# First attention of a two-layer vision tower: omega folded into the q and k weights on chip, biases by a row of ones, scores made by key row

### What is the reference?

```python
def _rfm_softmax(seq, omega, query):
    s = seq * float(d) ** (-0.25)
    s = jnp.einsum('bhld,fd->bhlf', s, omega)
    diag = jnp.sum(s, axis=-1, keepdims=True) / 2.0
    m = jnp.max(s, axis=-1, keepdims=True) if query else jnp.max(s, axis=(1, 3), keepdims=True)
    return float(F) ** (-0.5) * (jnp.exp(s - diag - m) + EPS)

c = jnp.einsum('ble,eo->blo', x, w_inp[0]) + b_inp
q, k, v = jnp.split(c, 3, axis=2)                  # then 12 heads of 16
qf, kf = _rfm_softmax(q, omega, True), _rfm_softmax(k, omega, False)
rhs = jnp.cumsum(kf[..., None, :] * vl[..., :, None], axis=0)     # over positions
a = jnp.einsum('lbhdf,lbhf->lbhd', rhs, qf)
denom = jnp.einsum('lbhf,lbhf->lbh', qf, jnp.cumsum(kf, axis=0))[..., None]
out = jnp.einsum('ble,eo->blo', heads_joined(a / (denom + EPS)), w_out[0]) + b_out
```

### What does the change do?

Five things are altered, all in the first attention.

1. **Omega into the weights.** The host no longer lays out `[q k]` weights by input row but by output row, with the bias as one more column (`wqkT0`). On chip, DVE scales omega's block diagonal and appends half the sum of each of its heads (`omega_bd`, 128 by 136); PE multiplies three blocks of the weights with it (L615) and ACT copies the result to `w_feat`: for each of 192 inputs and the bias row, 384 columns of exponents and 24 of half sums. The products of q and k then give exponents and half sums by token at once, tile by tile, with 408 columns (L695, L696).
2. **Biases by a row of ones.** `xn` gets a column of ones behind its 192 (POOL, at the start), which turns into row 64 of the tail; so the tail has 65 rows, and the doubled tail of the first layer norm goes. Values get their bias in the same way; their copy to `v_bd` moves from DVE to ACT.
3. **Epsilon** is added by ACT with the copy of the turned features; ACT's exponential writes `qk_pad` itself, and POOL's step goes.
4. **Scores by key row**: the roles of q and k in the score product are exchanged, with the loops in another order, so that the masked result is already what the value product wants; DVE's mask writes `probsT`, and the turns and copies of the probabilities go for this attention.
5. **Order and banks**: PE takes scores between the turns of the tiles; `turn_tokens(0)` uses banks 4 to 7; `x_rows` (the experts' gathered rows) becomes a tensor of its own, zeroed by POOL.

The diff, cut to its core:

```diff
@@ POOL
+            pool.memset(xn[:, :, D + 1:XW], 0.0).then_inc(pads_zeroed, 1)
+            pool.memset(xn[:, :, D:D + 1], 1.0).then_inc(pads_zeroed, 1)
+            pool.memset(x_rows[:, :, :], 0.0).then_inc(rows_zeroed, 1)
-                    for t in range(NT):
-                        pool.wait_ge(feat_exp, t + 1)
-                        pool.tensor_scalar(qk_pad[:, t, :, 0:HD], fexp[:, t], RFM_EPS, 1.0, ALU.add, ALU.mult).then_inc(qk_pad_ready, 1)
@@ ACT
+            act.wait_ge(w_feat_mm, 1)
+            for c, rows in ((0, slice(0, P)), (1, slice(0, DB + 1))):
+                w = ps[rows, 4 + c, 0:3 * (P + P // HD)].rearrange("p (b n) -> p b n", b=3)
+                act.copy(w_feat[rows, c, 0:2 * D].rearrange("p (b n) -> p b n", b=3), w[:, :, 0:P]).then_inc(w_feat_sb, 1)
+                act.copy(w_feat[rows, c, 2 * D:].rearrange("p (b n) -> p b n", b=3), w[:, :, P:]).then_inc(w_feat_sb, 1)
             turned_tokens(0)
-            for c in range(3):
-                act.wait_ge(qkT0_mm, c + 1)
-                act.activation(qkT0[:, c, :], ps[:, c, :], ACT.Identity, bias=bqk0[:, c:c + 1]).then_inc(qkT0_sb, 1)
...
+            def features_turned(t):
+                act.wait_ge(qk_padT_mm, t + 1)
+                bank = TURN_BANK[0][t]
+                act.activation(qk_padT[:, t].rearrange("p (b j) n -> p b (j n)", b=2), ps[:, bank:bank + 2, 0:HB * P], ACT.Identity,
+                               bias=const("rfm_eps")).then_inc(qk_padT_sb, 1)
...
+            features(0)
+            features(1)
+            values_out(0)
+            features_turned(0)
+            features(2)
+            features_turned(1)
+            features(3)
+            features_turned(2)
+            features_turned(3)
+            attention_out(0)
@@ PE
+            pe.wait_ge(attn0_dma, 16)
+            pe.wait_ge(omega_sb, 2)
+            for c, cols in ((0, slice(0, P)), (1, slice(P, D + 1))):
+                for b in range(3):
+                    last = nc.tensor.matmul(ps[0:cols.stop - cols.start, 4 + c, b * (P + P // HD):(b + 1) * (P + P // HD)],
+                                            wqkT0[:, b, cols], omega_bd[:, :], start=True, stop=True)
+            last.then_inc(w_feat_mm, 1)
...
+            def scores_by_key(t):
+                for j in range(HB):
+                    for b in range(IPT):
+                        for i in range(HG):
+                            rows, cols, half = slice(i * HPAD, i * HPAD + HD), slice(b * SEQ, (b + 1) * SEQ), slice(i % 2 * SEQ, (i % 2 + 1) * SEQ)
+                            last = nc.tensor.matmul(ps[half, 2 * t + i // 2, (j * IPT + b) * SEQ:(j * IPT + b + 1) * SEQ],
+                                                    qk_padT[rows, t, HB + j, cols], qk_padT[rows, t, j, cols], start=True, stop=True)
+                last.then_inc(scores_mm, 1)
+
+            def attention_0():
+                pe.wait_ge(w_feat_sb, 4)
+                rows = slice(0, DB + 1)
+                for t in range(NT):
+                    pe.wait_ge(xnT_sb, t + 1)
+                    nc.tensor.matmul(ps[:, t, 0:2 * D + 2 * H], xnT[:, 0, t * P:(t + 1) * P], w_feat[:, 0, :], start=True, stop=False)
+                    nc.tensor.matmul(ps[:, t, 0:2 * D + 2 * H], xnT[rows, 1, t * P:(t + 1) * P], w_feat[rows, 1, :], start=False, stop=True).then_inc(qk_mm, 1)
+                values_with_bias_row(wv0)
+                pe.wait_ge(qk_pad_ready, 1)
+                turn_heads(0, 0)
+                pe.wait_ge(qk_pad_ready, 2)
+                pe.wait_ge(v_sb, 4)
+                turn_heads(0, 1)
+                pe.wait_ge(qk_padT_sb, 1)
+                pe.wait_ge(feat_centred, 2)
+                scores_by_key(0)
+                pe.wait_ge(qk_pad_ready, 3)
+                turn_heads(0, 2)
+                pe.wait_ge(qk_pad_ready, 4)
+                pe.wait_ge(qk_padT_sb, 2)
+                turn_heads(0, 3)
+                scores_by_key(1)
...
+                scores_by_key(3)
+                for t in range(NT):
+                    pe.wait_ge(scores_read, t + 1)
...
@@ DVE
-                step(dve.tensor_reduce(fsum[:, t], s, X, ALU.add))
                 step(dve.tensor_reduce(foff[:, t, 0:H], s[:, 0:H], X, ALU.max))
                 after(step(dve.tensor_reduce(fmax[:, t], ps[:, t, D:2 * D], X, ALU.max)))
+                step(dve.tensor_tensor(foff[:, t, 0:H], foff[:, t, 0:H], half_sum[:, 0:H], ALU.add))
+                after(step(dve.tensor_scalar(foff[:, t, H:2 * H], half_sum[:, H:2 * H], fmax[:, t], None, ALU.add)))
...
+            for t in range(NT):
+                dve.wait_ge(scores_mm, t + 1)
+                dve.tensor_tensor(probsT[:, t].rearrange("p (g j) (b q) -> p g (j b) q", g=2, b=IPT),
+                                  ps[:, 2 * t:2 * t + 2, 0:HB * IPT * SEQ].rearrange("p g (m q) -> p g m q", q=SEQ),
+                                  const("causal").unsqueeze(1).unsqueeze(1).to_broadcast([P, 2, HB * IPT, SEQ]), ALU.mult).then_inc(scores_read, 1)
...
+PADS = 7
-TURN_BANK = ((4, 0, 4, 0), (4, 0, 2, 4))
+TURN_BANK = ((4, 6, 4, 6), (4, 0, 2, 4))
+TOKENS_BANK = ((4, 5, 6, 7), (1, 3, 5, 7))
```

More of the change, by code:

```diff
@@ L492, in turned_tokens @@
                     act.wait_ge(xnT_mm, r * NT + t + 1)
[L493 to L502 removed]
+                    act.copy(xnT[:, :, t * P:(t + 1) * P], ps[:, TOKENS_BANK[r > 0][t], 0:2 * P].rearrange("p (c n) -> p c n", c=2)).then_inc(xnT_sb, 1)
@@ new lines, in features_turned, with values_out @@
+            def features_turned(t):
[3 more added lines that the diff above has]
+                               bias=const("rfm_eps")).then_inc(qk_padT_sb, 1)
+            def values_out(a):
+                for g in range(2):
+                    act.wait_ge(v_mm, 2 * a + g + 1)
+                    for q in range(2):
+                        rows = slice(q * SEQ, (q + 1) * SEQ)
+                        act.copy(v_bd[rows, 4 * g:4 * g + 4, :, q * VW:q * VW + HD],
+                                 ps[rows, 6 + g, 0:2 * D].rearrange("p (b j d) -> p b j d", b=4, d=HD)).then_inc(v_sb, 1)
@@ L597, in values, with attention_out @@
                         for q in range(2):
-                            last = nc.tensor.matmul(dst(b, q), xnT[rows, 1, b * SEQ:(b + 1) * SEQ], w[rows, 1, q], start=False, stop=True, skip_group_check=True)
+                            last = nc.tensor.matmul(values_dst(b, q), xnT[rows, 1, b * SEQ:(b + 1) * SEQ], w[rows, 1, q], start=False, stop=True, skip_group_check=True)
                 last.then_inc(v_mm, 2)
+            def attention_out(a):
+                for t in range(NT):
+                    pe.wait_ge(att_ready, NT * a + t + 1)
+                    for c in range(2):
+                        last = nc.tensor.transpose(ps[:, 2 * t + 1, c * P:(c + 1) * P], att[:, t, c * P:(c + 1) * P], ident)
+                    last.then_inc(attT_mm, 1)
+                for t in range(NT):
+                    pe.wait_ge(attT_sb, NT * a + t + 1)
+                    for c in range(2):
+                        last = nc.tensor.matmul(ps[:, 2 * t, 0:D], attT[:, t, c, :], wo[a][:, c, :], start=(c == 0), stop=(c == 1))
+                    last.then_inc(proj_mm, 1)
@@ new lines, in attention_0 @@
+            def attention_0():
+                pe.wait_ge(w_feat_sb, 4)
+                rows = slice(0, DB + 1)
+                for t in range(NT):
+                    pe.wait_ge(xnT_sb, t + 1)
[16 more added lines that the diff above has]
+                scores_by_key(1)
+                pe.wait_ge(qk_padT_sb, 3)
+                scores_by_key(2)
+                pe.wait_ge(qk_padT_sb, 4)
+                scores_by_key(3)
+                for t in range(NT):
+                    pe.wait_ge(scores_read, t + 1)
+                    for b in range(IPT):
+                        for g in range(2):
+                            for j in range(HB):
+                                pair = 2 * j + g
+                                last = nc.tensor.matmul(ps[b * SEQ:(b + 1) * SEQ, 2 * t, pair * 2 * VW:(pair + 1) * 2 * VW],
+                                                        probsT[:, t, g * HB + j, b * SEQ:(b + 1) * SEQ], v_bd[:, IPT * t + b, pair, :], start=True, stop=True)
+                    last.then_inc(att_mm, 1)
+                attention_out(0)
```

171 lines of the change are left out of this document (83 added, 88 removed).

### Where does the old version spend its time?

How to read it: one execution, slowest core, us unless ns; L and a number is a source line. 1 busy time by engine, 2 the same in 40 slices (tenths; PEclk the granted TensorE clock), 3 DMA queues, 4 the chain that set the end, 5 groups by cost and what they waited for, 6 DMA issues and landing times.

```text
span 361.9 us, 7173 instructions
## 1 busy us (share of the span) xinstructions
PE 298.6 (83%) x2632; PEld 251.3 (69%) x2633; DVE 155.0 (43%) x456; ACT 104.7 (29%) x283; POOL 85.6 (24%) x95
## 2 busy tenths in 40 slices
PE   3868599535999999999999999993429669689994
PEld 3835499334999999999999999992315558535553
DVE  0423644674453333223233333110385993574553
ACT  0024514130333333333333333330210436421110
POOL 4200100004144444444444444422023100000000
PEclk9969859855999999999999999998558959789998
DMA  7996000101188787878777788721400000000001
GB/s 285 400 424 295 1 4 2 58 0 34 24 278 287 280 276 283 294 281 287 281 276 270 277 291 264 256 103 45 139 1 2 4 0 2 0 2 1 0 0 43
DMA packets 12993, 54.70 MB, mean 151 GB/s; under 512 B 3057, under 2 KB 6454, under 8 KB 8352
## 3 DMA queue, kind: packets, MB, share of 16 engines
q1 hardware_dynamic: 9408, 49.42, 36.9%
q0 software_dynamic: 3264, 3.69, 4.4%
q10 hardware_dynamic: 288, 1.15, 0.8%
HBM read 54.11 MB, written 4.26 MB: 161 GB/s over the span
## 4 chain that ended last, share of the span: by engine, by line
PE 71%; DVE 19%; issue 4%; ACT 2%; DMA 2%; DVEq 0%; POOL 0%; POOLq 0%; ACTq 0%
PE ps L751 18%; PE ps L719 13%; PE ps L724 8%; PE ps L821 3%; PE ps L809 3%; PE ps L573 3%; PE ps L709 3%; PE ps L640 2%; PE ps L812 2%; PE ps L632 2%; PE ps L624 2%; PE ps L701 2%; PE ps L659 2%; DVE probs L1123 1%; DMA wtokT<-in_tok_w 1%
## 5 line engine op out<-in xcount | busy, mean ns | idle before, releaser
L538 ACT ACTIVATE turned<-ps,route_in 128x128 f32<-128x128 f32 x204 | 56.2, 374 | 105.5 <-PE ps L724 105.5
L751 PE MATMUL ps<-expert_w,turned 128*128 128x192 f32 x408 | 72.0, 327 | 0.0
L751 PEld LDWEIGHTS ps<-expert_w,turned 128*128 128x128 f32 x408 | 65.5, 191 | 0.2
L453 POOL DMA_INDIRECT qkT<-xn_rows,row_ids x34 | 35.2, 1034 | 91.1 <-DVE row_ids L1008 90.2
L719 PE MATMUL ps<-fexp,expert_w 128*128 128x128 f32 x408 | 52.3, 280 | 0.0
L719 PEld LDWEIGHTS ps<-fexp,expert_w 128*128 128x128 f32 x408 | 51.1, 196 | 0.0
L465 POOL DMA_INDIRECT y_picks<-fexp,row_ids x34 | 35.3, 1038 | 46.4 <-DVE fexp L1091 40.4
L1091 DVE COPY fexp<-ps 128x192 f32<-128x192 f32 x34 | 12.2, 358 | 49.5 <-PE ps L751 49.3
L724 PE MATMUL ps<-fexp,expert_w 64*128 64x128 f32 x408 | 31.9, 289 | 0.0
L724 PEld LDWEIGHTS ps<-fexp,expert_w 64*128 64x128 f32 x408 | 25.4, 187 | 4.1
L1008 DVE TENSOR_TENSOR row_ids<-ps,cst 128x2 uint32<-128x2 f32 x34 | 5.4, 159 | 50.7 <-PE ps L709 50.4
(11 more groups left out here) (201 smaller groups left out, 362.1 us busy)
## 6 DMA issues: line engine op xcount, KB each, us to landing
expert_w<-in_experts SPq DMA_DIRECT2D x34, 1152.0 KB, 5.5
ffn<-in_ffn_in SPq DMA_DIRECT2D x1, 2592.0 KB, 26.3
probsT<-in_patches SPq DMA_DIRECT2D x4, 384.0 KB, 7.1
qk_padT<-y_picks SPq DMA_DIRECT2D x4, 384.0 KB, 4.8
attn_in<-in_attn_in SPq DMA_DIRECT2D x1, 1104.0 KB, 11.3
attn_w<-in_attn_w SPq DMA_DIRECT2D x1, 768.0 KB, 9.2
wtokT<-in_tok_w ACTq DMA_DIRECT2D x1, 576.0 KB, 5.1
cst<-shape_constants ACTq DMA_DIRECT2D x1, 545.5 KB, 7.2
```

Source lines behind the costliest of these rows:

```text
L453: pool.indirect_dma_start(out=x_rows[:, x_u, :], out_offset=None, in_=xn_rows, in_offset=bass.IndirectOffsetOnAxis(ap=row_ids[:, u % STEPS ...
L538: last = act.activation(hidden[:, u % 2, c, :], ps[:, 2 + 2 * (u % 2) + c // 3, (c % 3) * P:(c % 3 + 1) * P], ACT.Gelu, bias=b1T[:, c, bas ...
L751: last = nc.tensor.matmul(ps[:, 6 + u % 2, 0:D], hidden[:, u % 2, c, :], w2[:, u % RING, c, :], start=(c == 0), stop=(c == KH - 1))
```

### What were the times without the change?

| | |
|---|---|
| median of three runs | 362.21 us (361.51 to 363.68) |
| the profiled execution | 363.79 us |
| its span, first to last instruction | 361.9 us |
| PE busy in the span | 298.6 us (83%) |
| DVE, ACT, POOL busy | 155.0, 104.7, 85.6 us |
| mean granted clock of TensorE | 0.884 |
| embedding's end; first attention's last statistics | 16.6 us; 65.9 us |
| first expert product (PE L719) starts | 87.6 us |

### What happened to the run time?

The edit saved 3.5% of the run time.

The changed kernel takes 351.43 us (median of 4 runs, 347.41 to 353.48) where the kernel before takes 362.94 (4 runs, 361.51 to 364.36): a ratio of 0.9646, 95% interval 0.9544 to 0.9748. The ratio leaves out the run of 353.48, which counts as a slow execution. The change makes the kernel faster by 11.5 us between the medians; the forecast was 6.3 us, 355.9, with 350.5 to 360.5 as its range. Rival 1 (the clock holds through the scores, 351.9) is what came.

What follows compares the result with a forecast made beforehand. One chain of waits from the embedding's end (16.6 us) to the first attention's last statistics (65.9) bounds the kernel. Schedule gains 10.3, clock fall costs 4.0: net -6.3 from the 362.21 median gives 355.9 us, range 350.5 to 360.5.

Steps and rivals of the forecast that it cites:

- Rival 1: First attention: TensorE keeps 2.4 GHz through the scores, value product stays at 4.29 us; 351.9 us in all, chance 0.27.
- The fold: Omega multiplied into the q/k weights on PE (L615), 12 records right behind the embedding: 1.5 us, to 18.1.
- the two loads of 1.28: ACT's table loads before the fold's copies and before the root; with fold and copies, root at 22.3, 3.0 us lost.
- The added wait: Behind the values: turn of tile 1 and ACT's next jobs wait for ACT's four value copies, 1.9 us, to 37.6.
- the drain: About 1.38 us more per ACT table switch by the skill, 2.8 us for two; forecast left it out, citing the trace.
- the clock in the scores: First attention: TensorE falls to half clock in the scores, around 45, returning in the output projection; +4.0 us, chance 0.42.
- the value product's 3.2: Three quarters of the first value product's 4.29 us run at half clock and double: +3.2 us, bounds 0 and 4.3.
- the projection's 0.8: Output projection behind the first value product, clock back in its first half: +0.8 us; 2.0 if wholly at half.
- (2): Clock falls before the turns of tiles 2 and 3, in waits around 36 to 38: 359.0 us, chance 0.12.
- (3): Row groups sharing a PSUM bank can't run together, scores double, +5.7 us: 361.6 us, no change, chance 0.07.
- (4): Clock doesn't come back in the q/k product, which takes 11.0 us; scores and value product at half: 365.0 us, chance 0.06.
- (5): DVE's feature passes don't fit under the q/k product, features come at 38 or later; called unlikely, no chance of its own.

Runs made afterwards that it cites:

- early root: Changed kernel plus a root of one column at ScalarE's start, loading its table early: 350.97 us, ratio 0.9557; profiled executions 351.48 (1st) and 345.82 us (2nd).
- row group outermost: Changed kernel with only the score loops turned round, so one row group's products follow each other: 368.04 us in one execution.
- root first: Early root kernel with the first layer norm's root and token turns ahead of the folded weights' copies: 343.88 us, ratio 0.9397; profiled 343.46 (1st), 344.96 (2nd).
- values first: Root first kernel with the values' product put ahead of the q/k products: 350.93 us, ratio 0.9545.
- key row alone: Kernel before with only scores by key row and no turns of the probabilities: 361.87 us, ratio 0.9864; profiled executions 359.19 and 364.69 us.
- made on purpose: Changed kernel with six 768-column ScalarE copies between the values' product and their copies, idling TensorE 5.8 us: 360.38 us.
- after again: Changed kernel unaltered, run again on the chip of the later edits: 350.53 us, ratio 0.9559; profiled execution 349.72 us.
- fold alone: Changed kernel with the old scores and the probabilities' turns and copies put back: 361.9 us, ratio 0.9828; profiled executions 362.43 (1st) and 355.75 us (2nd).

### Why was the prediction wrong in size?

The schedule against the trace, both counted from the embedding's end:

| point | forecast | after |
|---|---|---|
| root ends | 5.7 | 5.4 |
| q/k products start | 7.8 | 8.1 |
| q/k products end | 16.0 | 14.9 |
| values end | 19.1 | 17.8 |
| scores start | 21.8 | 20.8 |
| value product starts | 29.1 | 26.1 |
| value product ends | 36.6 | 30.4 |
| stretch ends | 43.0 | 36.0 |

**Right:** everything that the diff itself says. The fold took 1.40 us (1.5 forecast), and the two loads of 1.28 stand in front of the root. The features run under the products, off the chain. The added wait is there: four copies from 33.41 to 35.43, TensorE idle from the turn of tile 0 to 35.57. The rest of the kernel kept its length but for the clock and the issue stop.

On the drain: the first copy begins at 18.35, 0.02 us behind the first load, and the early root took 2.66 us off the way to the root, two loads of 1.28 and little else. The drain that the Trainium skill (ScalarE: Activation LUTs, What ACT_TABLE_LOAD costs) adds to a switch is not in these traces.

**The step that failed: the clock in the scores.** 4.0 of the 7.0 us by which the stretch beats the forecast are the value product's 3.2 and the projection's 0.8, which weren't paid, since the clock didn't fall. Another 2.1 are the scores, sized from the earlier trace rows at 1.2 GHz, and the turns among them (1.57 us, 1.7 forecast): four tiles of scores took 3.7 us, not 5.7. By the old order's 1.10 a tile at 2.4 GHz, 1.3 of these 2.0 are the clock and 0.7 the new order, an estimate. The q/k products and the values give 1.3, as the clock came back 2.5 us after the dense products began and not 5.5 (3.1 to 3.8 in the other executions of these products that began them at half). These make 7.4; the turns and copies between the values and the scores give 0.4 back.

What was wrong with the reasoning: the rows of before show scores at 0.50 that had begun at 0.50, since the clock had fallen at 42.1, ahead of them. They tell that those scores, at 1.2 GHz, didn't bring the clock back, as row group outermost bears out at length; they don't tell that scores lose it. I read a state that was kept as a state that is entered. The condition to ask for was the clock at which the scores start, and my own schedule had that at 1.00.

**The mechanism and its price were real.** The forecast put the price at 4.0 us. The second execution of the root first paid 4.4 for a fall in the same place, values first 2.0 in the value product alone, the key row alone 3.3. Of the eight executions by key row that had the clock at 1.00 in the scores' last two tiles, not counting one that had only just got it back there, four kept it and four lost it in the scores or the value product. So the single number could only be right for one of two outcomes, and which comes changes between executions of one program.

**The rivals.** (1), the clock holds: it did, in both profiled executions of the changed kernel. Its 351.9 met the median of 351.43, but by luck, with a sum that is right only in total: the first attention gave 13.3 us and not 10.3, and the second lost 5.6 to the clock. (2), the fall ahead of the turns: made on purpose it cost 8.5 us, against the 7.1 between rivals 1 and 2; the scores slowed too, which both rivals had at their half-clock size already. (3), row groups that share a bank block each other: 1.35 to 1.49 a tile at 0.50, with two groups to a bank, against 1.42 with a bank each: no price to be seen here. The Trainium skill (TensorEngine Tiling, Restrictions and Gotchas, Gotcha 1) says that row tiles cannot access one bank at the same time; no cost of it shows in these runs. What did cost was one row group's products in a row into one half of one bank: 80 ns a record where 31 do with the groups taking turns. (4), slower, and (5), features late: neither came; the clock returned at 26.2, and the last features stand at 32.4, ahead of the values' end.

**What stays open** is what decides between the two outcomes. There is a pattern, not tested: a stop put down to issue ahead of the last scores of tile 3 was 0.26 us in the four executions that kept the clock (after, after again, early root 2nd, root first 1st), and 0.33 to 0.93 in the five that lost it there (fold alone 2nd, root first 2nd, key row alone twice, values first). In these five the fall came between the beginning of that stop and 2.1 us after its end. Against it: the first execution of the fold alone had a stop of 0.20 there and lost the clock, which it had only just got back.

What the stop waits for can be read from the traces as far as timing goes. In all ten executions that have it, a load of 16 KB on an instruction queue (q8) began 2.2 to 2.6 us before the stop ended. Where the stop was 0.20 to 0.33 us, that load had begun 2.1 to 2.4 us ahead of it; where it was 0.5 to 0.9 us, 1.4 to 2.0. So TensorE most likely waited for its own code, longer where the load began later. Why it began later isn't shown, nor that the longer stop is what costs the clock: no run took the stop away.

The wait of 2.2 us behind the values, 1.4 of them with TensorE idle, was survived by both executions of the changed kernel and ended in a fall in the first of the early root. In the second attention the value product was at full clock in 9 of 14 executions, whatever the kernel.

### What carries over to other kernels?

Take the clock of each dense stretch from the stretch ahead of it, and ask of a row at 1.2 GHz whether the work there lost the clock or only didn't win it back; where that stays open, forecast both outcomes with the price of a fall, since two executions of one program can differ by it. Compare two halves of a change only at equal clock: alone, one half gave 1.7 us here, and as part of the whole 4.5 to 5 at equal clock, by estimate. And look at the clock itself, not at the total: the second execution of the fold alone came out 6.7 us under the first with a fall of its own in it. A change that moves the head of a chain off a slow engine is worth following up: the root ahead of the fold's copies, and its table loaded early, gave another 6.7 us between medians of five runs.

### What did the runs show of the hardware?

- The order of small products of 16 rows counts: at 1.2 GHz a record took 31 ns with the four row groups taking turns, and 78 to 80 ns with six products of one row group in a row into one half of one bank. With one row group in a row but the two halves in turn, and a bank to each group, it took 30.
- A stop of TensorE under the name of issue ended 2.2 to 2.6 us after a 16 KB load on an instruction queue had begun, in all ten executions that have this stop; its own length was 0.20 to 0.93 us.
- TensorE can be busy without a gap for a long time at 1.2 GHz. With the row group outermost it was so from 39 to 66 us, through scores, turns and value product; one of these stretches:

```profile
52.00:54.00 2.00, 2.00 (x31) 2.00 (x32) 0.96 (x1) 0.00 (x0) 0.00 (x0) 0.50 0.04 8
```

- A table load can be moved ahead of its use by one instruction of the function on a single column: 1.28 us at 1.66, under the embedding's loads. The copies that follow then load none, though in the changed kernel a load stands in front of them.
